# Attention groups written out, the reciprocal at slot 25, and value products in parts of 256 columns

## The diff under test

Groups 1 to 15 are written out on every engine, without a loop. The reciprocal of the group before stands at slot 25 rather than 18. Each batch's product with the values is given in two parts (`PARTS`): a batch that had one piece of 512 columns has two of 256, and one that had two pieces keeps them. The parts of batch b stand at slots 4b + 8 and 4b + 10, over the group's end where that is past slot 35; before, what was past slot 35 stood at slot 35, and the last batch at slot 4 of the next group. The two copies of y stand at slots 3 and 7 rather than 1 and 6. The same loop edit is made for all five engines; it is shown once.

```diff
-LOOPS = 4
+INVERT_SLOT = 25
 LAG = 2 * HG
-LAST_VALUES = LAG - HG
-Y_COPY_SLOTS = (1, LAG - 2)
+Y_COPY_SLOTS = (3, LAG - 1)
+
+PARTS = []
+for _pieces in KINDS:
+    if len(_pieces) == 1:
+        _kt, _q, _w = _pieces[0]
+        PARTS += [[(_kt, _q, _w // 2, 0), (_kt, _q + _w // 2, _w // 2, _w // 2)]]
+    else:
+        PARTS += [[(*_pieces[0], 0), (*_pieces[1], _pieces[0][2])]]
 
 def values_at(s):
 
-    return [(b, i) for b in range(N_BATCH - 1) for i in range(len(KINDS[b]))
-            if min(HG * b + LAG + 2 * i, N_SLOT - 1) == s]
+    return [(slot // N_SLOT and -1, b, i) for b in range(N_BATCH) for i in range(2)
+            for slot in (HG * b + LAG + 2 * i,) if slot % N_SLOT == s]
...
             group(0, 0, 0, first=True)
-            with pe.Fori(0, LOOPS) as it:
-                for r in (1, 2, 3):
-                    group(N_RING * it + r, r % N_RING, it + r // N_RING)
-            for n in range(N_RING * LOOPS + 1, N_GROUP):
+            for n in range(1, N_GROUP):
                 group(n, n % N_RING, n // N_RING)
-            values(N_GROUP - 1, (N_GROUP - 1) % N_RING, N_BATCH - 1, 0)
+            for s in range(LAG):
+                for d, b, i in values_at(s):
+                    if d < 0:
+                        values(N_GROUP - 1, (N_GROUP - 1) % N_RING, b, i)
...
-                    if s == N_SLOT // 2 and not first and not last:
+                    if s == INVERT_SLOT and not first and not last:
                         invert(n - 1)
...
-                col = sum(w for _, _, w in KINDS[b][:i])
-                kt, q, w = KINDS[b][i]
+                kt, q, w, col = PARTS[b][i]
                 for j in range(HG):
                     ins = nc.tensor.matmul(y_ps[q // CH][j * HROW:(j + 1) * HROW, q % CH:q % CH + w],
                                            v_st[r][:, kt, j, :], prob[:, (HG * b + j) % N_PBUF, col:col + w],
-                                           start=(kt == 0), stop=False, skip_group_check=True)
-                if i == len(KINDS[b]) - 1:
+                                           start=(kt == 0 and i == 0), stop=False, skip_group_check=True)
+                if i == 1:
                     ins.then_inc(pv_done, 1)
...
-                    if s == LAST_VALUES and not first:
-                        values(n - 1, (r - 1) % N_RING, N_BATCH - 1, 0)
                     for d, i in units_beside(s):
                         if in_range(n + d, i):
                             maxima_unit(n + d, (r + d) % N_RING, turn + (r + d) // N_RING, i)
-                    for b, i in values_at(s):
-                        values(n, r, b, i)
+                    for d, b, i in values_at(s):
+                        if d == 0 or not first:
+                            values(n + d, (r + d) % N_RING, b, i)
```

More of the change, by code:

```diff
@@ L486, in _ @@
             group(0, 0, first=True)
-            with sp.Fori(0, LOOPS) as it:
-                for r in (1, 2, 3):
-                    group(N_RING * it + r, r % N_RING)
-            for n in range(N_RING * LOOPS + 1, N_GROUP):
+            for n in range(1, N_GROUP):
                 group(n, n % N_RING)
@@ L697, in _ @@
             group(0, 0, 0, first=True)
-            with act.Fori(0, LOOPS) as it:
-                for r in (1, 2, 3):
-                    group(N_RING * it + r, r % N_RING, it + r // N_RING)
-            for n in range(N_RING * LOOPS + 1, N_GROUP):
+            for n in range(1, N_GROUP):
                 group(n, n % N_RING, n // N_RING)
```

## The computation

```python
x = x + 0.5 * ffn(layernorm(x))
x = x + attn(layernorm(x))
x = x + 0.5 * ffn(layernorm(x))

# attn: 4 sequences, 16 heads of 8 dimensions, T = 1024
q_c, q_e = einsum('bthl,ld->bhtd', x @ Wq_down, Wq_up_c), einsum(..., Wq_up_e)
q = concatenate([q_c, apply_rope(q_e)])      # k likewise, v without the rotation
scores = einsum('bhqd,bhkd->bhqk', q, k) / sqrt(8)
att = softmax(where(causal, scores, -inf))
y = einsum('bhqk,bhkd->bhqd', att, v)
return y.transpose(0, 2, 1, 3).reshape(b, t, c) @ Wc
```

## Baseline

| | before |
|---|---|
| median of three runs | 766.2 us |
| profiled execution, its own time | 765.14 us |
| profiled execution, span | 762.3 us |
| TensorE matmul busy | 668.4 us (88%) |
| TensorE weight load busy | 314.1 us (41%) |
| VectorE busy | 608.3 us (80%) |
| ScalarE busy | 374.2 us (49%) |
| GpSimd busy | 151.9 us (20%) |
| mean granted clock of TensorE, of full speed | 0.915 |

### Its profile

One profiled execution on the slowest core, in us unless ns is written; L12 is line 12 of the kernel. 1 busy time (PEld: TensorE's weight loads), 2 busy tenths in 40 slices (PEclk: granted clock), 3 DMA queues, 4 the chain that ended last, 5 costly groups with the idle time before them and its releaser, 6 DMA issues.

```text
span 762.3 us, 15535 instructions
## 1 busy us (share of the span) xinstructions
PE 668.4 (88%) x4660; PEld 314.1 (41%) x4660; DVE 608.3 (80%) x1261; ACT 374.2 (49%) x725; POOL 151.9 (20%) x218
## 2 busy tenths in 40 slices
PE   2998887968999999799987999699999998776997
PEld 2964434533343333243332443234343323573443
DVE  6568888989898978598985998688798954556887
ACT  2510002551277757477765777477677786420000
POOL 4070112651021111122110222021222121300000
PEclk9999998995599989899996999899999999855999
DMA  8000000353101101101011011101011023110011
GB/s 282 5 0 0 1 0 0 130 174 110 36 10 52 39 16 51 44 13 51 33 25 48 19 37 51 34 21 48 19 39 51 5 63 117 29 41 0 1 55 55
DMA packets 34082, 34.41 MB, mean 45 GB/s; under 512 B 9952, under 2 KB 24544, under 8 KB 34016
## 3 DMA queue, kind: packets, MB, share of 16 engines
q1 hardware_dynamic: 34016, 33.50, 14.6%
HBM read 22.11 MB, written 10.75 MB: 43 GB/s over the span
## 4 chain that ended last, share of the span: by engine, by line
PE 58%; DVE 13%; SPq 11%; issue 7%; DMA 6%; ACT 3%; POOL 1%; DVEq 1%; ACTq 0%; POOLq 0%
PE bank L1136 14%; PE bank L1033 13%; PE bank L1117 11%; SPq L398 8%; PE bank L1104 8%; DVE pmax L900 5%; DMA den<-y_sb 4%; PE bank L990 3%; ACT prob L691 3%; SPq L418 2%; PE bank L982 2%; PE bank L1100 2%; DVE stats L723 2%; PE bank L1043 1%; DVE prob L849 1%
## 5 line engine op out<-in xcount | busy, mean ns | idle before, releaser
L900 DVE TENSOR_REDUCE pmax<-bank 128x1 f32<-128x512 f32 (+2 forms) x576 | 359.7, 681 | 56.1 <-PE bank L1104 53.1
L691 ACT ACTIVATE prob<-bank 128x512 f32<-128x512 f32 x576 | 310.3, 605 | 160.1 <-PE bank L1117 157.6
L1104 PE MATMUL bank<-stack_k,stack_q 48*128 48x128 bf16 (+2 forms) x1280 | 211.9, 280 | 8.9 <-DVE pmax L900 6.6
L1117 PE MATMUL bank<-stack_q,stack_k 50*128 50x512 bf16 (+3 forms) x768 | 192.3, 340 | 28.1 <-issue 16.1
L1136 PE MATMUL bank<-prob,v_st 128*32 128x512 f32 (+3 forms) x1536 | 170.4, 517 | 0.5 <-POOL prob L597 0.5
L597 POOL TENSOR_SCALAR_AFFINE_SELECT prob<-prob 128x512 f32<-128x512 f32 x128 | 79.4, 638 | 395.2 <-ACT prob L691 395.2
L1104 PEld LDWEIGHTS bank<-stack_k,stack_q 48*128 48x128 bf16 x1280 | 91.8, 99 | 86.6 <-DVE pmax L900 52.4
L1033 PE MATMUL bank<-xnt_all,ews 128*128 128x512 f32 x256 | 118.3, 620 | 8.0 <-DVE acc_odd L813 4.5
L1117 PEld LDWEIGHTS bank<-stack_q,stack_k 50*128 50x128 bf16 x768 | 57.0, 95 | 165.5 <-ACT prob L691 131.2
L1033 PEld LDWEIGHTS bank<-xnt_all,ews 128*128 128x128 f32 x256 | 50.0, 199 | 70.5 <-issue 57.5
L626 ACT COPY xnt<-bank 128x512 f32<-128x512 f32 x24 | 14.0, 585 | 96.0 <-PE bank L982 95.9
(11 more groups left out here) (92 smaller groups left out, 400.2 us busy)
## 6 DMA issues: line engine op xcount, KB each, us to landing
parts_dram<-parts SPq DMA_DIRECT2D x16, 384.0 KB, 3.5
stack_q<-parts_dram SPq DMA_DIRECT2D x32, 96.0 KB
stack_k<-parts_dram SPq DMA_DIRECT2D x32, 96.0 KB
x_sb<-x SPq DMA_DIRECT2D x4, 512.0 KB, 6.3
stack_q<-parts_dram SPq DMA_DIRECT2D x32, 64.0 KB
stack_k<-parts_dram SPq DMA_DIRECT2D x32, 64.0 KB
y_dram<-y_sb SPq DMA_DIRECT2D x64, 32.0 KB
y_sb<-y_dram SPq DMA_DIRECT2D x8, 256.0 KB, 2.9
```

The source lines that it names most:

```text
L691: nc.scalar.activation(prob[:, s % N_PBUF, :], st_ps[s % N_RING][:], ACT.Exp, scale=SCALE).then_inc(exp_done, 1)
L900: ins = nc.vector.tensor_reduce(pmax[:, j, qt:pieces[-1][0] + 1:step, c:c + 1], work[w][:].rearrange("p (a t) -> p a t", t=tiles * P), AX. ...
L1104: ins = nc.tensor.matmul(work[w][:, col:col + tiles * P], stack_q[r][rows, j // 2, qt * P:(qt + 1) * P], stack_k[r][rows, j // 2, k0 * P:( ...
L1117: ins = nc.tensor.matmul(st_ps[s % N_RING][:, col:col + w], stack_k[r][rows, j // 2, kt * P:(kt + 1) * P], stack_q[r][rows, j // 2, q:q + ...
```

## Timing with the edit

The edit saved 8.2% of the run time.

The changed kernel takes 699.6 us (median of four runs, 697.65 to 703.34), against 762.6 us for the kernel before on the same chip (758.06 to 768.15). The ratio is 0.9177, with a 95% interval of 0.9092 to 0.9262. The profiled execution took 698.91 us, with a span of 697.2 us and a mean granted clock of 0.931.

What follows compares the result with a forecast made beforehand. It took no engine as full in a steady group, the bound being a chain of waits alternating VectorE's maxima and TensorE's products through three banks. Sum: 766 - 19 - 8 - 6 = 733 us, range 723 to 747.

Steps and rivals of the forecast that it cites:

- The loop: At the attention's three jumps back TensorE stands for issue; with refilling and slower clock behind, writing out saves 19 us.
- The reciprocal: VectorE waited 8.1 us in nine groups for denominators; seven slots later they will have landed, saving 8 us.
- The parts: 512-column value products hold TensorE 0.99 us and starve VectorE's maxima; parts of 256 spread this, net gain 6 us, estimated.
- The price of the parts: Six batches per group each pay 0.15 us more, 14 us of TensorE time over 16 groups, mostly inside its waits.
- The way to slower: Twelve groups taken out of the loop each stall 5.2 us, giving about 798 us; called unlikely, chance of slower 0.03.
- The later copies of y: The moved copies of y in the attention should cost nothing, as their banks are wanted four slots later.

## Afterwards

### Why the prediction was wrong

The change took the kernel from 762.6 to 699.6 us; 733 us was predicted, with a range down to 723. The direction was right and the size half of what came. The main cause of the outcome is that VectorE's row maxima now run nearly without a gap. Over 29 half groups of the attention, which took 62.1 us less, VectorE's idle time fell from 66.1 to 12.0 us. It is busy for 23.3 us in a group of 23.9 us, where a group in the loop took 26.7 us, and a half with a turn of the loop in it took 20.3 us rather than 13.3.

- **The loop: predicted 19 us, measured 28.5.** The step was right in kind. With the loops alone written out the kernel took 734.0 us, 28.5 us less by the medians, and 24 us by its ratio of 0.9681. The turns were sized well, as 19 us against 21.2 from the halves with a turn. What was left out is that transfers were also issued more slowly in the loop: twelve loads took 10.4 us in it and 8.9 without. Written out, VectorE's waits for the denominators fell from 8.1 to 2.8 us, and two halves outside the turns, 15.5 and 14.45 us long and in part at the lower clock behind two of these waits, took 13.3 us. Together this makes 29.9 of the 31.8 us between the two traces. The kernel before stood 5.2, 5.3 and 5.7 us at its three jumps back, and once the loops were written out no such stall was left in the attention. The Trainium skill, Runtime: NRT & Kernel Launch, "Instruction fetch mechanics", says that fetching ahead is purely sequential and that a taken branch to code outside the fetched pages has to wait for it; the trace agrees.
- **The reciprocal: predicted 8 us, measured 0.8 by itself.** Moved alone, with the loops out and the value products as before, it brought 734.0 to 733.3 us, and the traced attention 1.1 us; most of the wait that it was to save had gone with the loop. Its real part was not foreseen. With the value products in their new order and the reciprocal left at slot 18, the kernel took 760.0 us. The denominators land 15.3 us behind the group's first load in either order, but the faster group reaches slot 18 after 13.5 us rather than 15.05. VectorE waits 1.8 us on average, TensorE stands with it, and behind 11 of the 13 waits its granted clock then fell to half for some us (0.55 over the next 3 us in one case). At slot 22 it took 701.0 us. So the move is a condition for the rest rather than a gain of its own.
- **The parts: predicted 6 us, measured 33.7. This is the step that failed.** From 733.3 us, with loops out and the reciprocal at 25, the new order and width of the value products, with the copies of y moved too, led to 699.6. The prediction took 37 us of VectorE's waits for maxima products and guessed, with no reckoning behind it, that a sixth would go. The 37 us were too many, as 26.3 us were left once the loops were out, but most of what there was went: 27.5 us with the old order and 9.8 us with the new. Beside those listed waits, gaps too short to be listed, and the overlap of one maximum with the next that each gap costs, made seven maxima take 4.49 us rather than 4.26; over the attention VectorE's busy time fell by another 7.8 us (345.4 to 337.6). Two mechanisms share it. Whole products of 512 columns, spaced, took 722.3 us, so halving them is worth 22.7 us: they hold TensorE for 0.99 us, longer than a slot of about 0.66 us. Halves piled at the group's end as before, with both halves of the last batch in one slot of the next group, took 715.3 us, so the spacing is worth 15.7 us. The prediction spoke of the first only; it overlooked that the products of the seventh and eighth batch stood back to back in slots 34 and 35.
- **The price of the parts, 0.15 us in each of six batches: at least in part hidden.** A value part of 256 columns still takes 0.57 us in the chain. VectorE is idle for only 0.6 us in a group of the kernel after, so the 0.9 us of the price cannot all lengthen it. TensorE is itself listed as busy throughout such a group, so it is not shown that all of the price is hidden, and no run isolates it.
- **The way to slower, code in a straight line arriving no faster than after a jump: it did not come about.** The written-out kernel shows no such stall, and with the loops alone written out 29 half groups took 379.9 us rather than 411.7.
- **The later copies of y were taken to cost nothing.** No run isolates them, but the traces bear it out. With the copies at their new slots and the reciprocal at slot 18, the second copy ends 2.0 to 3.1 us before the transfers that read it are issued, in each of the 13 groups where these stand behind twelve loads; with the reciprocal at slot 25 the margin is 2.6 to 3.0 us.

The sum of 19, 8 and 6 was too small also because it priced each part in the kernel as it was. The parts depend on each other: the order of the value products gains 33.7 us with the reciprocal at slot 25, and costs 26 us (734.0 to 760.0) with it at slot 18.

### What to carry to other kernels

Find the engine whose own work, once it is fed without a gap, nearly fills the beat, and price a change by how much of that engine's idle time it takes away, the unlisted short gaps with it: compare the time of a run of equal instructions with the best such run. Where such an engine is fed by another that works in order, the feeder's other work should come in pieces shorter than the beat and evenly spaced, as it did here. When a schedule gets faster, go through everything that waits on a transfer at a fixed place in it: the transfer doesn't get faster, and a place that was just late enough no longer is.

### What the runs showed of the hardware

- A short stall can cost more than its length. With the reciprocal at slot 18, 13 waits of 1.8 us on average, 23.5 us in all, made the kernel 60 us longer, as TensorE's granted clock fell to 1.2 GHz behind 11 of them. The kernel before had nine such waits at the same place: behind those of 1.49 and 1.22 us the clock fell as well, and behind the seven of 0.2 to 1.1 us it did not. The length alone does not decide it, as waits of 1.73 and 1.08 us with the reciprocal at slot 18 passed without a fall. The Trainium skill, TensorE: Matmul & The Clock Gate, "What's actually happening", says that the throttled state is the default and that activity releases it; the traces agree, with 1.00 ahead of the stalls and 0.55 behind one.
- A maximum over 512 columns has a record of 0.67 to 0.69 us on VectorE, but when its data is there the next one starts 0.60 us after the start of the one before. A gap therefore costs its own length and about 0.08 us more.
- A jump back over three groups of code cost 5.2 to 5.7 us with TensorE, VectorE and ScalarE nearly idle, and 6.95 to 7.19 us in all (20.24 to 20.48 us less 13.29).
- Twelve transfers issued from loop code took 10.4 us to the next issue behind them, and 8.9 us with the loops written out. Within one trace, 10.4 us in the loop stand beside 8.95 us in the group written out behind it.
